# Multiply the edge attributes once in the convolution, store the product, and let the relation's gathers add to it

**Profile.** One profiled execution on the slowest core, in us unless ns is written; L12 is line 12 of the kernel. 1 busy time (PEld: TensorE's weight loads), 2 busy tenths in 40 slices (PEclk: granted clock), 3 DMA queues, 4 the chain that ended last, 5 costly groups with the idle time before them and its releaser, 6 DMA issues. The chain is left out here.

```text
span 5040.7 us, 76241 instructions
## 1 busy us (share of the span) xinstructions
PE 3866.4 (77%) x19917; PEld 3458.3 (69%) x19917; DVE 2948.9 (59%) x8048; ACT 1631.1 (32%) x2985; POOL 3436.7 (68%) x3536
## 2 busy tenths in 40 slices
PE   4555555655999999996976656666659999999997
PEld 3555555554888888885866555555558888888884
DVE  6555555557333333334786667666676666666665
ACT  1111111113333333335863333233334444444432
POOL 3777777742777777777646777777745777777760
PEclk7776777676666665667997677777779999999999
DMA  4333333327333333334755444444426666666651
GB/s 120 103 105 103 105 103 104 103 67 128 106 102 102 102 102 102 102 103 143 220 150 149 130 128 130 129 129 130 129 91 189 177 178 179 178 178 179 179 158 33
DMA packets 491437, 649.05 MB, mean 129 GB/s; under 512 B 94519, under 2 KB 354059, under 8 KB 490798
## 3 DMA queue, kind: packets, MB, share of 16 engines
q0 software_dynamic: 132032, 325.99, 22.4%
q1 hardware_dynamic: 346462, 312.02, 22.3%
q10 hardware_dynamic: 12560, 6.52, 0.9%
HBM read 554.38 MB, written 89.82 MB: 128 GB/s over the span
## 5 line engine op out<-in xcount | busy, mean ns | idle before, releaser
L1181 POOL DMA_INDIRECT by_src<-R,p_idx x832 | 831.7, 1000 | 342.5 <-issue 222.9
L1596 POOL DMA_INDIRECT R<-table_ps,r_idx x832 | 815.7, 980 | 340.2 <-issue 210.6
L1376 POOL DMA_INDIRECT R<-table_kv,h_idx x832 | 809.5, 973 | 320.7 <-issue 293.9
L646 POOL DMA_INDIRECT R<-table,c_idx x784 | 747.4, 953 | 275.4 <-issue 230.7
L1406 PE MATMUL psum<-R,h_oh 128*128 128x137 f32 x1664 | 358.9, 379 | 407.9 <-issue 234.3
L679 PE MATMUL psum<-R,c_oh 128*128 x1664 | 330.9, 360 | 424.4 <-DVE R L738 415.1
L1406 PEld LDWEIGHTS psum<-R,h_oh 128*128 128x128 f32 x1664 | 308.2, 267 | 450.4 <-issue 449.2
L679 PEld LDWEIGHTS psum<-R,c_oh 128*128 128x128 f32 x1664 | 279.6, 254 | 475.6 <-issue 475.6
L1731 DVE TENSOR_TENSOR R<-R,psum 128x256 f32 x832 | 343.6, 413 | 380.8 <-PE psum L1630 379.7
L760 DVE TENSOR_TENSOR R<-R,psum 128x128 f32 x832 | 238.5, 287 | 466.0 <-PE psum L679 373.9
L1618 PE MATMUL psum<-w_L_gnn_re_w,r_ea 128*128 128x256 f32 x1664 | 495.9, 380 | 2.5 <-issue 2.5
(11 more groups left out here) (337 smaller groups left out, 7764.6 us busy)
## 6 DMA issues: line engine op xcount, KB each, us to landing
R<-by_src SPq DMA_DIRECT2D x220, 260.0 KB, 3.1
r_ea<-in_ea_t SPq DMA_DIRECT2D x832, 64.0 KB
R<-in_ea_t SPq DMA_DIRECT2D x196, 256.0 KB
R<-rel_rows SPq DMA_DIRECT2D x104, 256.0 KB
R<-lo_rows SPq DMA_DIRECT2D x104, 256.0 KB
h_rel<-rel_rows SPq DMA_DIRECT2D x208, 128.0 KB, 3.2
r_rel<-rel_rows SPq DMA_DIRECT2D x208, 128.0 KB
by_src<-R,p_idx POOLq DMA_INDIRECT x832, 2.4
```

Source lines behind the costliest of these rows:

```text
L646: g.indirect_dma_start(out=rows[:, u, :], out_offset=None, in_=table, in_offset=bass.IndirectOffsetOnAxis(ap=idx[:, j // GROUPS % 2, u:u + ...
L1181: g.indirect_dma_start(out=by_src, out_offset=bass.IndirectOffsetOnAxis(ap=idx[:, u:u + 1], axis=0), in_=rows[:, u, :], in_offset=None).th ...
L1376: g.indirect_dma_start(out=rows[:, u, :], out_offset=None, in_=table, in_offset=bass.IndirectOffsetOnAxis(ap=idx[:, u:u + 1], axis=0)).the ...
L1596: g.indirect_dma_start(out=rows[:, u, :], out_offset=None, in_=table, in_offset=bass.IndirectOffsetOnAxis(ap=idx[:, u:u + 1], axis=0)).the ...
```

**Old kernel.**

| what | value |
|---|---|
| time, median of 3 | 5049.08 us |
| the profiled execution's own time | 5042.45 us |
| its span | 5040.7 us |
| mean granted TensorE clock | 0.785 of full speed |
| PE / PEld busy | 77% / 69% |
| DVE / ACT / POOL busy | 59% / 32% / 68% |
| HBM read / written | 554.38 MB / 89.82 MB |
| SyncE queue / GpSimd's gathers and scatters, share of 16 DMA engines | 22.3% / 22.4% |

**Computes.**

```python
N, E, D, HID = 6250, 100000, 128, 256

# layer 0, convolution
h = x @ w1.T + b1
msg = silu(h[src] + (edge_attr @ we.T + be))            # E x 128
agg = segment_sum(msg, dst, num_segments=N)
...
# layer 3, relation
rel_inputs = concatenate([objects[senders], objects[receivers], edge_attr], axis=-1)
rel_effects = relu(rel_inputs @ re_w1 + re_b1) @ re_w2 + re_b2   # hidden: E x 256
agg_effects = segment_sum(rel_effects, receivers, num_segments=N)
```

**Change tried.** The convolution multiplies each tile of attributes with one matrix of 384 columns: the relation's 256 (`re_w1`, third part) beside its own 128. The product of half a group (2 tiles) fills two PSUM banks, with three such pairs in turn. ScalarE copies the 256 columns to SBUF and SyncE stores them to `edge_part` in HBM (512 KB for a group). In the relation SyncE loads the stored tile (128 KB) into the gather's buffer in place of the attributes (64 KB), the gather has `compute_op=ALU.add`, and the attribute matmul is gone. The lane row that the one-hot compare reads moves from PSUM to SBUF.

```diff
--- before.py
+++ after.py
@@ -611,10 +611,17 @@
         ring = room[:, 0:RING * D].rearrange("p (u d) -> p u d", d=D)
         rows = room[:, RING * D:(RING + U) * D].rearrange("p (u d) -> p u d", d=D)
         ea = room[:, (RING + U) * D:(RING + 2 * U) * D].rearrange("p (j e) -> p j e", e=G * P)
+        used = (RING + 2 * U) * D
+        part = room[:, used:used + GROUPS * G * HID].rearrange("p (j q d) -> p j q d", j=GROUPS, d=HID)
+        used += GROUPS * G * HID
+        both = room[:, used:used + HID + D]
+        kept, both_ready, part_out = sem("kept"), sem("both_ready"), [sem(f"part_out{j}") for j in range(GROUPS)]
+        HALF = G // 2
+        of_banks = lambda h, cols: k.psum[:, 2 * (h % 3):2 * (h % 3) + HALF, cols]
         oh = sb("oh", [P, 2, G, P], F32)
         ea_in = [sem(f"ea_in{j}") for j in range(GROUPS)]
         row_in = k.row_in
-        ea_free, row_free, idx_ready, pool_turn = sem("ea_free"), sem("row_free"), sem("idx_ready"), sem("pool_turn")
+        row_free, idx_ready, pool_turn = sem("row_free"), sem("idx_ready"), sem("pool_turn")
         product, summed, msg_ready, oh_ready, spread, added = (
             sem(n) for n in ("product", "summed", "msg_ready", "oh_ready", "spread", "added"))
         same_high = sb("same_high", [P, SB, P], BF16)
@@ -622,17 +629,27 @@
         PER = RING // G
         TURNS = PER // GROUPS
         STEP_GROUPS = STEPS // G
-        lane, lane_set = k.psum[:, 7, 0:P], sem("lane_set")
+        lane = k.lane[:]
         of_ring = lambda j: ring[:, G * j:G * j + G, :]
         with nc.Block() as block:
             @block.sync
             def _(sp):
                 def load(i, j):
-                    sp.wait_ge(ea_free, PER * i + j + 1)
+                    n = PER * i + j
+                    if n >= GROUPS:
+                        sp.wait_ge(product, 2 * (n - GROUPS) + 2)
                     sp.dma_start(ea[:, j % GROUPS, :], k.ea_t[:, bass.ds((PER * i + j) * (G * P), G * P)]
                                  ).then_inc(ea_in[j % GROUPS], 16)
 
-                staggered(PER, (load, 0, TILE_GROUPS))
+                def store(i, j):
+                    n = PER * i + j
+                    sp.wait_ge(kept, 2 * n + 5)
+                    sp.dma_start(k.edge_part[n * G * P:(n + 1) * G * P, :].rearrange("(q p) d -> p q d", p=P), part[:, j % GROUPS]
+                                 ).then_inc(part_out[j % GROUPS], 16)
+
+                staggered(PER, (load, 0, TILE_GROUPS), (store, GROUPS, TILE_GROUPS))
+                for j in range(GROUPS):
+                    sp.wait_ge(part_out[j], 16 * (TILE_GROUPS // GROUPS))
 
             @block.gpsimd
             def _(g):
@@ -651,32 +668,31 @@
 
             @block.tensor
             def _(pe):
-                pe.sem_inc(ea_free, GROUPS)
                 pe.sem_inc(spread, 2)
-                pe.matmul(lane, k.ident[:], k.lane[:], start=True, stop=True).then_inc(lane_set, 1)
+                pe.wait_ge(both_ready, 2)
                 regs = {}
 
                 def edge_product(i, j):
                     n = PER * i + j
-                    pe.wait_ge(summed, n + 1)
                     pe.wait_ge(ea_in[j % GROUPS], 16 * (TURNS * i + j // GROUPS) + 16)
-                    for q in range(G):
-                        mm = pe.matmul(k.psum[:, j % 2, q * D:(q + 1) * D], ea[:, j % GROUPS, q * P:(q + 1) * P],
-                                       k.w["L0_gnn_wet"][:], start=True, stop=True)
-                    mm.then_inc(product, 1)
-                    pe.wait_ge(product, n + 1)
-                    pe.sem_inc(ea_free, 1)
+                    for h in (2 * n, 2 * n + 1):
+                        pe.wait_ge(kept, h + 1)
+                        for q in range(HALF):
+                            at = (h % 2 * HALF + q) * P
+                            mm = pe.matmul(k.psum[:, 2 * (h % 3) + q, 0:HID + D], ea[:, j % GROUPS, at:at + P], both,
+                                           start=True, stop=True)
+                        mm.then_inc(product, 1)
 
                 def sum_into_nodes(i, j):
                     n = PER * i + j
                     if j % GROUPS == 0:
                         regs["slot"] = load_steps(nc, pe, k.slot, n * G, RING - 1)
                     pe.wait_ge(msg_ready, min(n + 1, TILE_GROUPS) if isinstance(n, int) else n + 1)
-                    pe.wait_ge(summed, min(n + 4, TILE_GROUPS + 2) if isinstance(n, int) else n + 4)
+                    pe.wait_ge(summed, 2 * min(n + 2, TILE_GROUPS))
                     pe.wait_ge(oh_ready, n + 1)
                     pe.wait_ge(added, G * n + G)
                     for q in range(G):
-                        mm = pe.matmul(k.psum[:, 2 + j % 2, q * D:(q + 1) * D], oh[:, j % 2, q, :],
+                        mm = pe.matmul(k.psum[:, 6 + j % 2, q * D:(q + 1) * D], oh[:, j % 2, q, :],
                                        ring[:, bass.ds(regs["slot"][G * (j % GROUPS) + q], 1), :], start=True, stop=True)
                     mm.then_inc(spread, 1)
 
@@ -684,15 +700,27 @@
 
             @block.scalar
             def _(a):
+                a.sem_inc(kept, 3)
+                nc.scalar.copy(both[:, 0:HID], k.w["L3_gnn_re_w1"][:, 2 * HID:3 * HID]).then_inc(both_ready, 1)
+                nc.scalar.copy(both[:, HID:HID + D], k.w["L0_gnn_wet"][:]).then_inc(both_ready, 1)
+
+                def keep(i, j):
+                    turn = TURNS * i + j // GROUPS
+                    if turn > 0:
+                        a.wait_ge(part_out[j % GROUPS], 16 * turn)
+                    for h in range(2):
+                        n = 2 * (PER * i + j) + h
+                        a.wait_ge(summed, n + 1)
+                        nc.scalar.copy(part[:, j % GROUPS, h * HALF:h * HALF + HALF], of_banks(n, slice(0, HID))).then_inc(kept, 1)
+
                 def act(i, j):
-                    a.wait_ge(summed, PER * i + j + 3)
+                    a.wait_ge(summed, 2 * (PER * i + j) + 2)
                     nc.scalar.activation(of_ring(j), of_ring(j), ACT.Silu).then_inc(msg_ready, 1)
 
-                staggered(PER, (act, 0, TILE_GROUPS))
+                staggered(PER, (keep, 0, TILE_GROUPS), (act, 0, TILE_GROUPS))
 
             @block.vector
             def _(v):
-                v.sem_inc(summed, 2)
                 v.sem_inc(row_free, GROUPS)
                 v.sem_inc(added, 2 * G)
                 v.memset(k.count[:, :, CYCLES:NT], 0.0)
@@ -709,8 +737,6 @@
                 v.tensor_scalar(hi, hi, -1.0, None, ALU.add).then_inc(marked, 1)
                 v.wait_ge(marked, 4)
 
-                v.wait_ge(lane_set, 1)
-
                 def match_high(i, j):
 
                     if j % GROUPS == 0:
@@ -732,13 +758,15 @@
 
                 def message(i, j):
                     n = PER * i + j
-                    v.wait_ge(product, n + 1)
-                    for q in range(G):
-                        v.wait_ge(row_in[G * (j % GROUPS) + q], 16 * (TURNS * i + j // GROUPS) + 16)
-                    v.tensor_tensor(of_ring(j).rearrange("p q d -> p (q d)"), k.psum[:, j % 2, :],
-                                    rows[:, G * (j % GROUPS):G * (j % GROUPS) + G, :].rearrange("p q d -> p (q d)"),
-                                    ALU.add).then_inc(summed, 1)
-                    v.wait_ge(summed, n + 3)
+                    for h in (2 * n, 2 * n + 1):
+                        at = h % 2 * HALF
+                        u = G * (j % GROUPS) + at
+                        v.wait_ge(product, h + 1)
+                        for q in range(HALF):
+                            v.wait_ge(row_in[u + q], 16 * (TURNS * i + j // GROUPS) + 16)
+                        v.tensor_tensor(of_ring(j)[:, at:at + HALF, :], of_banks(h, slice(HID, HID + D)), rows[:, u:u + HALF, :],
+                                        ALU.add).then_inc(summed, 1)
+                    v.wait_ge(summed, 2 * n + 2)
                     v.sem_inc(row_free, 1)
 
                 def next_idx(i, j):
@@ -758,7 +786,7 @@
 
                         v.wait_ge(added, G * n + q + 2 * G)
                         v.tensor_tensor(agg[:, bass.ds(t, 1), :], agg[:, bass.ds(t, 1), :],
-                                        k.psum[:, 2 + j % 2:3 + j % 2, q * D:(q + 1) * D], ALU.add).then_inc(added, 1)
+                                        k.psum[:, 6 + j % 2:7 + j % 2, q * D:(q + 1) * D], ALU.add).then_inc(added, 1)
 
                 staggered(PER, (match_high, 0, TILE_GROUPS), (one_hot, 0, STEP_GROUPS), (message, 0, TILE_GROUPS),
                           (next_idx, 0, TILE_GROUPS), (add_sums, 1, STEP_GROUPS), (count_high, 0, TILE_GROUPS))
@@ -1545,11 +1573,10 @@
                            shared=of_source)
         node_chain, zeroed, x_stored, weights_in = sem("node_chain"), sem("zeroed"), sem("x_stored"), sem("weights_in")
         idx = sb("idx", [P, U], I32)
-        ea = sb("ea", [P, U, P], F32)
         rel = sb("rel", [P, GROUPS, G * P], BF16)
```

(18 more changed lines are left out.)

**Estimate beforehand.** The prediction took DMA transfers to bound the relation: gathers 643, loads 393 and relative rows 98 make 1134 us, 60 more than now. With the convolution at 0, 5049 + 60 = about 5109 us, range 5008 to 5290.

**After the run.** The kernel now needs 9.0% more time.

The changed kernel takes 5500.45 us (median of 8 runs, 5498.9 to 5507.23) against 5048.36 us for the kernel before on the same chips (8 runs). The ratio is 1.0899, 95% interval 1.0887 to 1.0911: 9% slower, about 452 us. The profiled execution has a span of 5495.4 us, 454.7 us more than the 5040.7 of before.

What follows compares the result with a forecast made beforehand.

Steps and rivals of the forecast that it cites:

- the 60 us of the forecast: Relation: loss expected from DMA transfers, 643 + 393 + 98 = 1134 us against about 1074 now.
- What TensorE frees cannot pass GpSimd's floor: Relation: removing attribute matmuls (91.6 of 200 us of TensorE) gains at most 34 us, since GpSimd alone needs 1040.
- The convolution hides its new work: Convolution: three times the columns in TensorE's attribute product cost 0 to 40 us, likeliest 0, as more work raises the clock.
- The forecast's 3.5 us of TensorE work for a group: Convolution: TensorE's work per group at full clock, against 5.0 us for its four gathers; 6.9 at half clock.
- The transfers decide: Relation: gathers' 378 us become 643 when adding; with loads 393 and relative rows 98, 1134 us, 60 more than now.
- 1.7 times the time of a plain gather: Relation: guessed transfer price of an adding gather, taken between one and two times the plain one; gives 643 us.
- GpSimd's own work: Relation: GpSimd's work for an adding gather may grow; 0.1 us each would be 83 us, not added to the sum.

**Why the prediction was wrong.**

The forecast was slower, 5109 us, range 5008 to 5290. The direction was right; the size was far off, and 5500.45 us lies outside the range. That the direction was right is luck in part: the 60 us of the forecast stood for the DMA engines as the limit, which they were not, and the loss came from an engine that had no term in the sum.

**What TensorE frees cannot pass GpSimd's floor (held).** The forecast said that TensorE sets the relation's pace before, that without the attribute product it is off the path, and that at most 34 us can be gained, as GpSimd needs 1.25 us for a gather. With the whole change except the adding, so with plain gathers, the kernel took 5026.38 us against 5051.91 for the kernel before (15 runs beside it), 0.45% less, and the relation's gathers 1052.7 us in place of 1084.2.

**The convolution hides its new work (held).** I expected 0 in the likeliest case. The kernel before with only its convolution changed (wide product, copies and stores) took 5054.58 us against 5051.91 (ratio 1.0008, 0.9998 to 1.0017). Its granted clock went from 0.71 (400 to 600 us of the kernel before) to 0.97, close to the full 2.4 GHz: TensorE was busy for 152.83 us of 200 in place of 116.28, though it has twice the columns to go through. The forecast's 3.5 us of TensorE work for a group at full clock was a little low: in the changed kernel 149.64 us for the 39.5 groups of 200 us are 3.8, at a granted clock of 0.98, and still under the 5.0 of GpSimd's four gathers.

**The transfers decide (the first wrong step).** The forecast took the DMA engines as the relation's limit and 1.7 times the time of a plain gather for an adding one. The factor was somewhat low. GpSimd's queue in 200 us of the relation, before (155 gathers) and after (108):

```profile
q0 software_dynamic: 7422, 20.29, 34.3%
```

```profile
q0 software_dynamic: 15505, 14.13, 49.6%
```

That is 7.1 us of summed engine time for a plain gather and 14.7 for an adding one, 2.08 times (1.94 against the 7.6 us that a plain one takes beside the larger loads of the changed kernel). The Trainium skill, "DMA: Bandwidth & Descriptors", section "Rules for kernel authors", says that an accumulating DMA reads its destination and writes it later. The measured doubling agrees with that. But the engines were not the limit. In the changed kernel they are busy for 0.80 of the relation, and with the loads of the stored product taken away (after the first cycle) for 0.57, at 5513.22 us in one run. Even the true factor would have given the sum 378 x 2.08 + 393 + 98 = 1277 us, where 1546 were measured; 0.80 of those 1546 are 1237 us, so the sum was near the work of the engines and far from the time of the loop.

**GpSimd's own work (the step that missed the outcome).** The forecast gave it one sentence (it "may grow as well; 0.1 us would be 83 us") and left it out of the sum, which put it at nothing. This is the main cause of the 9%: the gather instruction on GpSimd takes 1546 ns when it adds and 946 ns when it does not. Shown by doing it alone: the kernel before with adding gathers in the relation, their buffer zeroed once ahead of the loop, and nothing else of the change, took 5487.88 us (one run) against 5051.91, and 1542.1 us from the first gather to the last in place of 1084.2. Shown by undoing it alone: the changed kernel with plain gathers took 5026.38 us. In numbers: one gather each 1.55 + 0.30 = 1.85 us, where 0.30 is the gap between two; before, one each 1084.2 / 831 = 1.305 us, 0.05 of it slack behind TensorE, as GpSimd alone needs 1.25. So 0.60 - 0.05 = 0.55 us for each of 832, about 458 us, against a measured 462.

**What the 0.6 us goes by.** Not bytes: adding half a row (512 bytes in place of 1 KB, still 128 rows) left the instruction at 1546 ns. Not pressure from the transfers: it stays at 1546 with the DMA share at 0.57 or 0.80, and the plain gather at 946 with 0.80. The Trainium skill, "Perfetto Trace Analysis", section "DMA Instruction — SWDGE (GPSIMD)", says that the end of such an instruction in the profile is the end of making descriptors, not of moving data. This trace agrees: the adding gather's rows land 5.0 us (median) after the issue, the instruction ends after 1.55. By that page the 0.6 us would be descriptor work, which the half row fits. The packets change too: 143.6 for an adding gather (15505 for 108) against 47.9 for a plain one (7422 for 155), 96 more, which is what one packet to a row in place of one to four rows would give (128 in place of 32). But at an even price per packet, their number does not account for the 0.6 us. The convolution's plain gathers, also of 128 rows, but of 512 bytes, make 31.9 packets each (158 gathers in these 200 us of the changed kernel):

```profile
q0 software_dynamic: 5047, 10.34, 20.3%
```

They take 945 ns, the relation's plain ones 946, with 16 packets more. At an even price (600 ns for 96 packets) those 16 would cost 100 ns. What in an adding gather costs GpSimd its 0.6 us stays open; a gather with fewer rows was not run.

**The reasoning behind the miss.** The page of before prices three plain gathers, with rows of 512 bytes (L646) and 1 KB, at nearly the same mean of 953 to 980 ns:

```profile
L1596 POOL DMA_INDIRECT R<-table_ps,r_idx x832 | 815.7, 980 | 340.2 <-issue 210.6
L1376 POOL DMA_INDIRECT R<-table_kv,h_idx x832 | 809.5, 973 | 320.7 <-issue 293.9
L646 POOL DMA_INDIRECT R<-table,c_idx x784 | 747.4, 953 | 275.4 <-issue 230.7
```

That says that GpSimd's cost does not follow bytes, and nothing about a gather of another kind. I put the unknown price on the resource that I could compute, the DMA engines, and not on the one that was already within 4% of the limit.

**What to carry to other kernels.**

Before a second kind of work is folded into an instruction, find the engine that issues it and its slack in that loop: here GpSimd had 0.05 us left in the 1.305 between two gathers and was handed 0.6. An addition moved into a gather takes nothing from VectorE if VectorE must read the rows anyway (its addition of the rows takes 681 ns on average before and 689 after); it buys only the matmul, here 31.5 us of loop by the plain gather's run, at a price of some 490 (1546.2 against 1052.7). When no trace at hand has the price of an operation, carry it as a term of the sum with a wide range on every engine that it touches.

**What the hardware showed that was not expected.**

- An adding gather of 128 rows keeps GpSimd for 1546 ns, a plain one for 946 (945 to 955 between runs and loops), whether the rows are 512 bytes or 1 KB and however busy the DMA engines are (0.57 to 0.80). Why adding costs the 0.6 us is open.
- It takes 14.7 us of summed DMA engine time where a plain one takes 7.1 to 7.6, and 96 packets more. Their number alone does not explain the 0.6 us on GpSimd: a plain gather with 48 packets (946 ns) takes it no longer than one with 32 (945 ns).
- The DMA engines moved 235 GB/s at a share of 0.80 with plain gathers, and 160 GB/s at the same 0.80 with adding ones.
- More work made TensorE's clock rise and cost nothing: in the convolution 0.71 to 0.97 with the wide product (TensorE busy for 152.83 us of 200 in place of 116.28), and the kernel before with its convolution alone changed took 5054.58 us against 5051.91.
